# Last units of a wide attention: two result banks, a separate bank for the last turn, and a new order of small steps

## What was changed

For units 30 and 31 the values go to banks 0 and 1 and not to bank 4, and the turned heads of unit 31 go to bank 2 and not to bank 5, with no wait for the low part of unit 30. On TensorE the values of units 30 and 31 stand ahead of the turn of the heads in their step, and the network's first tokens are turned in step 33, not 34. Unit 31's output products are issued in two parts: two that need only the high part, then the one with the low part. On VectorE the weights of units 30 and 31 stand ahead of `heads_out`, the low parts of units 28 to 31 come one step later, the split of the network's first tokens comes in step 35 and not in 37, and the second half of the normalization's `scale` comes in step 31 and not in 32. ScalarE takes the network's first tokens in step 34, not 35, and behind the copy of the probabilities.

```diff
--- before.py
+++ after.py
@@ -460,6 +460,12 @@
             def output_bank(self, n):
                 return 6 + n % 2 if self.gated else 4 + n
 
+        def values_bank(n):
+            return 4 if n < 30 else n - 30
+
+        def headsT_bank(n):
+            return 5 if n < 31 else 2
+
         mlp1 = FFN(1, FM, True, ACT.Relu, "bg1", "bl1")
 
         class Experts(FFN):
@@ -1140,7 +1146,7 @@
 
                 def round_headsT(it, n):
                     act.wait_ge(headsT_done, n + 1)
-                    act.activation(headsT_hi[:, n % 2, :], bank[5][:, :], ACT.Copy).then_inc(headsT_hi_ready, 1)
+                    act.activation(headsT_hi[:, n % 2, :], bank[headsT_bank(n)][:, :], ACT.Copy).then_inc(headsT_hi_ready, 1)
 
                 def queries(it, n):
                     if n == 0:
@@ -1172,8 +1178,8 @@
                 def enter_mlp(it, n):
                     enter_halves(mlp1)
 
-                pipelined(act, [(take_tokens, (1,), 0), (enter_mlp, (0,), 35),
-                                (copy_probsT, range(32), 3), (exps, range(32), 2), (copy_own, range(32), 1),
+                pipelined(act, [(take_tokens, (1,), 0), (copy_probsT, range(32), 3),
+                                (enter_mlp, (0,), 34), (exps, range(32), 2), (copy_own, range(32), 1),
                                 (queries, range(32), 0), (evacuate_state_keys, (1,), 0),
                                 (lambda it, n: round_heads(wo1, wo_hi, 0), (2,), 0),
                                 (lambda it, n: round_heads(wq1, wq_hi, 1), (4,), 0),
@@ -1635,15 +1641,15 @@
                         pe.wait_ge(state_values_ready, 2)
                     pe.wait_ge(wide_probsT_ready, n + 1)
                     for i in range(4):
-                        m = mm(b4(4)[:, i, :], probT[:, 0, 4 * (n % 2) + i, :], iv[:, n // 16 * 4 + i, :])
+                        m = mm(b4(values_bank(n))[:, i, :], probT[:, 0, 4 * (n % 2) + i, :], iv[:, n // 16 * 4 + i, :])
                     m.then_inc(pv_done, 1)
 
                 def turn_heads(it, n):
                     pe.wait_ge(heads_ready, 4 * (n + 1))
-                    if n > 0:
+                    if 0 < n < 31:
                         pe.wait_ge(headsT_ready, n)
                     for i in range(4):
-                        t = pe.transpose(b4(5)[:, i, :], heads[:, n % 2, i, :], ident[:, :])
+                        t = pe.transpose(b4(headsT_bank(n))[:, i, :], heads[:, n % 2, i, :], ident[:, :])
                     t.then_inc(headsT_done, 1)
 
                 def output(it, n):
@@ -1654,10 +1660,17 @@
                         pe.wait_ge(attn_split, 4)
                     elif n == 16:
                         pe.wait_ge(y_copied, 1)
-                    pe.wait_ge(headsT_ready, n + 1)
-                    m = split_products(bank[6][:, :], lambda part: head_part((wo_lo, wo_hi)[part], h),
-                                       lambda part: (headsT_lo, headsT_hi)[part][:, n % 2, :],
-                                       h == 0, h == H - 1)
+                    if n < 31:
+                        pe.wait_ge(headsT_ready, n + 1)
+                        m = split_products(bank[6][:, :], lambda part: head_part((wo_lo, wo_hi)[part], h),
+                                           lambda part: (headsT_lo, headsT_hi)[part][:, n % 2, :],
+                                           h == 0, h == H - 1)
+                    else:
+                        pe.wait_ge(headsT_hi_ready, n + 1)
+                        mm(bank[6][:, :], head_part(wo_lo, h), headsT_hi[:, n % 2, :], start=False, stop=False)
+                        mm(bank[6][:, :], head_part(wo_hi, h), headsT_hi[:, n % 2, :], start=False, stop=False)
+                        pe.wait_ge(headsT_ready, n + 1)
+                        m = mm(bank[6][:, :], head_part(wo_hi, h), headsT_lo[:, n % 2, :], start=False, stop=True)
                     if h == H - 1:
                         m.then_inc(wo_done, 1)
 
@@ -1672,9 +1685,9 @@
                     transpose_half(0, iv, mlp1.entry_bank(0))
 
                 pipelined(pe, [(queries, range(32), 0), (turn_state, (0,), 0), (own_sums, range(32), 1),
-                               (output, range(32), 6), (turn_heads, range(32), 4), (turn_own, range(32), 1),
-                               (values, range(32), 3), (turn_sums, (15, 31), 7), (turn, range(32), 2),
-                               (scores, range(32), 0), (state_rest, (0,), 1), (enter_mlp, (0,), 34)],
+                               (output, range(32), 6), (values, (30, 31), 3), (turn_heads, range(32), 4),
+                               (turn_own, range(32), 1), (values, range(30), 3), (turn_sums, (15, 31), 7), (turn, range(32), 2),
+                               (scores, range(32), 0), (state_rest, (0,), 1), (enter_mlp, (0,), 33)],
                           32, 1, lambda: None)
 
             def route(weight, experts, src, at=7):
@@ -2271,7 +2284,7 @@
 
                 def low_headsT(it, n):
                     dve.wait_ge(headsT_hi_ready, n + 1)
-                    dve.tensor_tensor(headsT_lo[:, n % 2, :], bank[5][:, :], headsT_hi32[:, n % 2, :],
+                    dve.tensor_tensor(headsT_lo[:, n % 2, :], bank[headsT_bank(n)][:, :], headsT_hi32[:, n % 2, :],
                                       ALU.subtract).then_inc(headsT_ready, 1)
 
                 def maxima(it, n):
@@ -2302,7 +2315,7 @@
                     dve.wait_ge(mva_ready, n + 1)
                     dve.wait_ge(pv_done, n + 1)
                     for i in range(4):
-                        dve.scalar_tensor_tensor(heads[:, n % 2, i, :], b4(4)[:, i, :],
+                        dve.scalar_tensor_tensor(heads[:, n % 2, i, :], b4(values_bank(n))[:, i, :],
                                                  r[:, 0, 4 * (n % 4) + i:4 * (n % 4) + i + 1],
                                                  mva[:, n % 2, i, :], ALU.mult, ALU.add)\
                             .then_inc(heads_ready, 1)
@@ -2349,12 +2362,13 @@
                         dve.sem_inc(norm_tok_ready, 1)
 
                 st.close()
-                pipelined(dve, [(heads_out, range(32), 4), (weights, range(32), 3), (state_values, (0,), 2),
-                                (maxima, range(32), 1), (low_headsT, range(32), 4), (second_tokens, (0,), 2),
+                pipelined(dve, [(weights, (30, 31), 3), (heads_out, range(32), 4), (weights, range(30), 3),
+                                (state_values, (0,), 2),
+                                (maxima, range(32), 1), (low_headsT, range(28), 4),
+                                (low_headsT, range(28, 32), 5), (lambda it, n: split_input(0), (0,), 35), (second_tokens, (0,), 2),
                                 (residual, (15, 31), 7),
-                                (lambda it, n: split_input(0), (0,), 37),
                                 (statistics, (0, 2), 23), (variance, (0,), 26), (centre, (0, 2), 27),
-                                (scale, (0, 2), 30)], 32, 1, st.close)
+                                (scale, (0,), 30), (scale, (2,), 29)], 32, 1, st.close)
 
             def route(experts, biases, give=(), at=7):
```

## What the kernel has to compute

```python
def _L1_xattn_ref(state_seq, input_seq, Wk, bk, Wv, bv, Wq, bq, Wo, bo, Wg, bg, Wl, bl, Wm, bm, g1, b1, g2, b2):
    ...
    ik = input_seq @ Wk + bk
    mk = state_seq @ Wk + bk
    iv = input_seq @ Wv + bv
    mv = state_seq @ Wv + bv
    q = jnp.einsum('bmd,hdp->bhmp', state_seq, Wq) + bq[None, :, None, :]
    inp_score = jnp.einsum('bhmp,bsp->bhms', q, ik)
    self_score = jnp.sum(q * mk[:, None], axis=-1, keepdims=True)
    score = jnp.concatenate([self_score, inp_score], axis=-1)
    score = score / jnp.sqrt(jnp.asarray(p_, jnp.float32))
    attn = jax.nn.softmax(score, axis=-1)
    v_in = jnp.einsum('bhms,bsp->bhmp', attn[..., 1:], iv)
    v_self = attn[..., 0:1] * mv[:, None]
    heads = (v_in + v_self).transpose(0, 2, 1, 3).reshape(b_, m_, h_ * p_)
    attn_out = heads @ Wo + bo
    x1 = _layernorm(attn_out + state_seq, g1, b1)
    mlp = jax.nn.relu(x1 @ Wg + bg) * (x1 @ Wl + bl) @ Wm + bm
    return _layernorm(mlp + x1, g2, b2)
```

## The kernel as it stood

| what | value |
|---|---|
| time, median of 3 runs | 775.16 us (774.05 to 778.88) |
| the profiled execution's own time | 773.79 us |
| its span in the trace | 772.0 us |
| TensorE (PE) busy | 714.9 us, 93% |
| VectorE (DVE) busy | 520.0 us, 67% |
| ScalarE (ACT) busy | 459.2 us, 59% |
| GpSimd (POOL) busy | 419.8 us, 54% |
| granted TensorE clock, mean | 0.993 of full speed |

### Profiler output for the unedited kernel

One profiled execution on the slowest core, in us unless ns is written; L12 is line 12 of the kernel. 1 busy time (PEld: TensorE's weight loads), 2 busy tenths in 40 slices (PEclk: granted clock), 3 DMA queues, 4 the chain that ended last, 5 costly groups with the idle time before them and its releaser, 6 DMA issues. The chain is left out here.

```text
span 772.0 us, 14614 instructions
## 1 busy us (share of the span) xinstructions
PE 714.9 (93%) x5071; PEld 578.7 (75%) x5071; DVE 520.0 (67%) x1380; ACT 459.2 (59%) x1388; POOL 419.8 (54%) x414
## 2 busy tenths in 40 slices
PE   6989999998899999898989999979889899999896
PEld 3657887776788887776877788756668788888796
DVE  6888666676766666576656677668866266666566
ACT  3993456664877776663134777479924356666322
POOL 6875157774666644534122677467640388786311
PEclk9999999999999999999999999999999999999999
DMA  7003032220000000000004345100020332210000
GB/s 289 7 2 151 1 125 83 82 69 1 2 1 2 8 2 1 1 2 1 8 22 128 130 130 155 70 2 2 3 68 1 98 110 69 82 56 1 1 0 28
DMA packets 16360, 38.45 MB, mean 50 GB/s; under 512 B 1896, under 2 KB 6272, under 8 KB 16032
## 3 DMA queue, kind: packets, MB, share of 16 engines
q1 hardware_dynamic: 16288, 37.53, 14.7%
HBM read 36.87 MB, written 0.66 MB: 49 GB/s over the span
## 5 line engine op out<-in xcount | busy, mean ns | idle before, releaser
L1369 PE MATMUL banks<-input_hi,weights_in_lo 128*128 128x512 f32 x296 | 120.7, 408 | 6.7 <-PEq L1770 2.1
L1369 PE MATMUL banks<-input_lo,weights_in_hi 128*128 128x512 f32 x296 | 115.9, 392 | 0.0
L1369 PE MATMUL banks<-input_hi,weights_in_hi 128*128 128x512 f32 x296 | 115.7, 391 | 0.0
L1080 ACT ACTIVATE probabilities<-banks,neg_max 128x128 f32<-128x128 f32 x256 | 91.0, 465 | 12.7 <-DVE neg_max L2140 12.6
L899 POOL TENSOR_TENSOR hidden_lo<-hidden,hidden_hi 128x512 fp32r<-128x512 f32 x50 | 64.6, 1296 | 38.8 <-ACT hidden L1239 35.4
L727 POOL TENSOR_TENSOR rstd<-var_eps,neg_half 128x4 f32<-128x4 f32 x23 | 23.8, 1033 | 98.3 <-POOLq L726 85.5
L1080 ACT ACTIVATION_READ_ACCUMULATOR probabilities<-banks,neg_max 128x1 f32 x256 | 72.9, 305 | 0.0
L1369 PEld LDWEIGHTS banks<-input_hi,weights_in_lo 128*128 128x128 f32 x296 | 55.8, 189 | 21.8 <-DVE hidden_lo L2504 3.4
L906 POOL TENSOR_TENSOR hidden<-hidden,scratch 128x512 f32<-128x512 f32 x48 | 62.0, 1295 | 18.1 <-ACT hidden L1225 15.9
L1369 PE MATMUL banks<-hidden_hi,weights_out_lo 128*128 128x512 f32 x164 | 67.6, 412 | 1.5 <-POOL weights_out_lo L889 1.2
L856 POOL TENSOR_TENSOR weights_in_lo<-weights_in,weights_in_hi 128x256 fp32r<-128x256 f32 (+2 forms) x30 | 37.7, 1258 | 56.2 <-ACT weights_in_hi L1250 55.3
(11 more groups left out here) (300 smaller groups left out, 1839.7 us busy)
## 6 DMA issues: line engine op xcount, KB each, us to landing
scratch<-cw_rows SPq DMA_DIRECT2D x25, 512.0 KB, 3.7
weights_out<-w_in SPq DMA_DIRECT2D x17, 256.0 KB, 2.7
weights_in<-w_in SPq DMA_DIRECT2D x8, 512.0 KB, 3.8
weights_in<-w_in SPq DMA_DIRECT2D x9, 256.0 KB, 2.7
weights_in<-w_in SPq DMA_DIRECT2D x16, 128.0 KB, 2.2
weights_out<-w_in SPq DMA_DIRECT2D x16, 128.0 KB, 2.1
wq<-w_in SPq DMA_DIRECT2D x1, 1024.0 KB, 5.2
wo<-w_in SPq DMA_DIRECT2D x1, 1024.0 KB, 7.5
```

The lines of the kernel that those rows point to most:

```text
L1080: act.activation(prob[:, n // 2 % 2, h, :], b8(n % (2 if prune else 3))[:, i, :], ACT.Exp, bias=neg_max8[:, n % 4, i:i + 1], accum_out=z[: ...
L1369: return pe.matmul(o, l, rh, start=start, stop=stop, **kw)
```

## On the chip

The edit hardly moved the run time (-0.43%).

The kernel after takes 772.7 us (median of 20 runs, 769.77 to 774.87). The kernel before, run beside it, takes 775.6 us (median of 20 runs, 773.21 to 779.45). The ratio is 0.9957, with a 95% interval of 0.9942 to 0.9973, so by the ratio the kernel is 2.1 to 4.5 us faster, 3.3 us in the middle; the two medians differ by 2.9 us. The profiled execution of after has a span of 768.9 us.

The account below looks back on a forecast made before the run. No engine is full; the last units run as a chain through VectorE, TensorE and ScalarE. 1.45 + 0.4 - 0.1, about 1.7 us, nearly all reaches the end: 773.0 us predicted, between 770.8 and 775.4 us.

Parts of the forecast that it names:

- one shortened chain: Last attention units, VectorE, TensorE and ScalarE: overlapping links start the last turn of heads 1.45 us earlier.
- saved behind it: Behind the last low part: two of unit 31's three output products no longer wait for it, saving about 0.4 us.
- last turn starts: Turn of unit 31's heads on TensorE: starts at 349.6 after heads at 349.5, 1.45 us earlier than before.
- turn of unit 29 starts: TensorE, held by the delayed low part of unit 28 (0.69 us): comes at about 344.7, 0.2 us earlier.
- values of unit 31 end: TensorE, with the network's tokens and one output ahead of them: end at about 348.3.
- turn of unit 28 comes later by: Scaling in step 31 delays unit 28's heads by 0.6 us, of which TensorE had all but 0.1 us in hand.
- the turn of the network's tokens: TensorE, ahead of the values of unit 31: counted at 0.6 us.
- one output: TensorE, ahead of the values of unit 31: counted at 0.9 us.
- The scaling moved ahead: VectorE, step 31: pushes the heads of unit 28 back by 0.6 us, costing 0.1 us in the sum.
- The strongest counter-case: TensorE waits as late low parts and tokens ahead of unit 30's rounding cost more than early values give: 776.0 us.

Follow-up runs that it names:

- VectorE's part alone: Kernel before with only VectorE's order changed: weights of units 30 and 31 ahead of the heads, low parts of units 28 to 31 one step later; ratio 0.9998 to before.
- the one turn bank: Kernel after with the last turn of heads back in bank 5 and unit 31's output in one piece behind the low part; ratio 0.9979 to before.
- 9 products of delay: Kernel after with 9 unused products of 128 columns between the copy of the summed heads and their turn back; ratio 0.9989 to before.
- 18 products of delay: Kernel after with 18 unused products of 128 columns between the copy of the summed heads and their turn back; ratio 1.0018 to before.

## Review

### Why the prediction was right, and where its sum was off

The prediction held in direction and range: it said 773.0 us, between 770.8 and 775.4, and 772.7 us was measured. That the two differ by only 0.3 us is in part luck. The forecast gain was 1.7 us, which with 773.0 us puts the kernel before at 774.7 us. The kernel before took 775.6 us in 20 runs, 0.9 us more, and the gain was 3.3 us by the ratio (2.9 us by the medians), also more than said. The two misses cancel.

**The main cause.** The last three units of the attention run as a chain through VectorE, TensorE and ScalarE, and the change lets its links overlap. From the maximum of unit 29 to the residual behind the attention, the trace before has 23.09 us and the trace after 20.93 us: 2.16 us less, with TensorE's waits for the heads in it down from 2.6 to 0.4 us. What follows hangs on that residual. From it to the turn of the second half of the tokens for the network behind the gated one, the distance is 37.37 us before and 37.26 us after (355.48 to 392.85, and 353.72 to 390.98), and 37.24 to 37.29 us in the six changed kernels, wherever the residual stood. With the residual put back 4.05 us by unused products, the kernel took 0.6% more than after, and with it put back 2.04 us, 0.3% more, which left it 0.11% under before (0.23% under to 0.01% over).

**The new orders only work together.** The prediction counted the early values and VectorE's new order as one shortened chain, and that was right. With TensorE's part alone (values of units 30 and 31 in own banks and ahead of the turn of the heads) the stretch was 23.09 us, no shorter at all: VectorE still did the low part of a unit ahead of the next unit's heads. With the order of VectorE's weights and low parts alone changed it was 24.89 us, some 0.6 us of it from a spell of half clock: the turn then waited for the late low part and the values still waited for the turn. With both orders, but one bank for all turns and the last output in one piece, it was 22.03 us. The own banks of the values were in no run put back by themselves, nor was the scaling that was moved a step ahead.

**The bank of the last turn and the split output.** The prediction's chain had the last turn start as soon as its heads are there, and 0.4 us saved behind it by issuing two of the last three products ahead of the low part. From the last turn to the residual the traces have 4.42 us before (351.06 to 355.48) and 3.96 after (349.76 to 353.72), 0.46 less. Both undone together, the stretch grew by 1.10 us and the kernel took 0.9979 of before and not 0.9957: they are half of the gain. In that trace 0.68 us of the 1.10 lie ahead of the last turn, which waited for the low part of unit 30, and 0.42 us behind it. So the own bank is the larger part, and the prediction, whose last turn starts with its heads, holds it without a term of its own. In one bank the turn has to wait, since it would overwrite what the low part still reads. The Trainium skill, in PSUM — Partial Sum Buffer (PSUM bank collisions raise a hardware error), says that two engines on one bank and the same 32 partitions collide even at different addresses, while different banks are free of it; no run here tried the access without the wait.

**The sum was too small, 1.7 us for 2.16.** With 0.40 us taken off for the trace's late start, the steps compare so:

| step | forecast | measured |
|---|---|---|
| turn of unit 29 starts | 344.7 | 344.99 |
| values of unit 31 end | 348.3 | 348.07 |
| last turn starts | 349.6 (1.45 earlier) | 349.36 (1.70 earlier) |
| saved behind it | 0.4 | 0.46 |
| turn of unit 28 comes later by | 0.1 | 0.44 |

Two terms were mis-sized, with opposite signs. The larger is the work from the turn of unit 29 to the end of the values of unit 31: 3.6 us in the forecast, 3.08 measured. The forecast put 0.6 us for the turn of the network's tokens and 0.9 us for one output in a row, the lengths that rows give. But matmuls overlap: what one group costs the next is the distance of their starts. The tokens' turn starts at 346.29, the output at 346.65 and the values at 347.42, so the two cost 0.36 + 0.77 = 1.13 us and not 1.5. The turn of probabilities ahead of them cost 0.44 us to the next start (345.85 to 346.29), against its length of 0.60.

**The scaling moved ahead cost more than said.** The heads of unit 28 started 0.94 us later (340.05 less 0.40, against 338.71) and not 0.6: behind the 0.60 us of scaling VectorE also idled 0.33 us, as it waited until its own scaling was done before it signalled TensorE and reset the counter. The turn of unit 28 slid by 0.44 us and not by 0.1. This was the second mis-sized term, and the trace shows it pass down the chain. The product that the next maximum waits for stands behind that turn on TensorE. So the maximum of unit 31 came 0.49 us late, before:

```profile
341.14 0.69 DVE L2281 TENSOR_REDUCE row_max<-banks 128x4 f32<-128x512 f32 x1 [0.83 <-PE banks L1616]
```

and after:

```profile
342.03 0.69 DVE L2294 TENSOR_REDUCE row_max<-banks 128x4 f32<-128x512 f32 x1 [0.37 <-PE banks L1622]
```

From there VectorE ran without a gap to the end of the low part of unit 28 (345.24), which releases the turn of unit 29 at 345.39. That turn came 0.29 us later than forecast. The last turn still came 0.25 us earlier than forecast, as the shorter work behind made up for it. The sum then had 0.1 us taken off separately, which the measured 1.70 us holds already. The differences add up: 0.25 ahead of the last turn, 0.06 behind it and 0.1 for that term are the 0.41 us between 1.75 and 2.16. How much the moved scaling gives on balance is not shown, as no run puts it back alone.

**The strongest counter-case didn't come.** It was that the network's tokens, taken earlier on ScalarE, and the late low parts would make TensorE wait. After has 0.2 us of waits for a low part, and with the tokens back in their old steps the stretch was 21.09 us against 20.93.

**What stays open.** The middle of the measured gain, 3.3 us, lies 1.1 us over the 2.16 us of the stretch, but its interval (2.1 to 4.5 us) holds them. Behind the residual the trace of after is shorter by some 1.4 us more, and half of that is one spell of low clock. In the trace before TensorE fell to the lower clock level at the entry of the network after the gated one, where it has just waited 1.99 us; in the trace after, with the same wait, it didn't. The view by windows of before:

```profile
392.00:397.00 5.00, 4.15 (x21) 4.03 (x22) 1.34 (x2) 1.08 (x2) 0.57 (x1) 0.66 0.10 28
```

and of after, in the same place of the program:

```profile
390.10:395.10 5.00, 3.45 (x24) 3.11 (x25) 1.37 (x2) 1.38 (x3) 0.60 (x1) 1.00 0.08 28
```

The third figure from the end is the granted clock, 0.66 against 1.00. One group of fillers there, from the timeline, took 3.15 us before

```profile
393.31 3.15 PE L1369 MATMUL banks<-identity 128*128 128x128 f32 x14
```

and 1.73 us after:

```profile
391.44 1.73 PE L1375 MATMUL banks<-identity 128*128 128x128 f32 x14
```

From the turn ahead of these fillers to the products behind the spell it is 6.74 us before (392.85 to 399.59) and 6.02 us after (390.98 to 397.00), so the spell cost 0.72 us. Three other traces had no such spell there but one near 316 to 321 us: VectorE's part alone, the one turn bank, and 9 products of delay. The kernel after with the tokens as before had both and still kept the gain, the one with 18 products of delay had both too, and TensorE's part alone had the one at 393 us. So the spell is not tied to the new order in these traces, though with one trace of each kernel that is not shown for all runs. The other half, some 0.7 us, is not explained.

The seven changed kernels all lie lower in time than their stretch says, by some 0.5 to 2 us, and this is not explained either. They are not seven independent signs, as four of them are set against one set of runs of before and two against another. For five the stretch lies inside the interval of the time. With the tokens as before the stretch says 2.0 us and the interval begins at 2.4 us faster; with VectorE's part alone the stretch says 1.8 us slower and the interval ends at 1.2, and 0.6 us of that stretch were the low clock of one execution.

### What to carry to other kernels

Where a pipeline runs dry at its end, follow one unit through all engines and look at what stands ahead of it in each engine's order: an early product gains nothing while another engine's order still ties it to the unit before, so change both orders in one step, and where a turn then waits only for its bank to be read, give it another bank. For a group of matmuls take the distance to the next start, not its length. And judge a gain of some tenths of a per cent by a stretch between two instructions that both traces share, as whole executions scatter by more than that.

### What the runs showed of the hardware

Spells at half of the clock come and go from trace to trace in the same places of the program. The trace before has two inside the program, near 393 to 397 and 509 to 513 us, ahead of which TensorE had waited 1.99 and 4.23 us; the trace after has one, near 506 to 510 us; the one with 18 products of delay has three, near 316 to 323, 398 to 402 and 511 to 518 us. All of them also have one in their last 2.7 to 3.3 us, where TensorE is done. Over the 20 runs of after the mean granted clock ranged from 0.987 to 0.996 and the time from 774.1 us at the lowest clock to 770.6 us at the highest. The Trainium skill, in TensorE: Matmul & The Clock Gate (What's actually happening), says that the array's clock has only two levels, 1.2 and 2.4 GHz, and that the same kernel can meet the clock gate in another phase each time. The traces agree: in whole slices of 1 us inside such a spell the granted clock was 0.50 of full speed (394 to 396 us before), and 1.00 in those beyond its ends (392 and 397 us).

A transfer's landing varies too. Of the first weights (tile `weights_in`) that are brought in near 400 to 430 us, one landed 3.8 us after its issue in the trace before, and none later than 2.2 us in the trace after, as the view of that tile shows (before at 408 to 432 us, then after at 406 to 430):

```profile
DMA to landing us min/median/max: 2.2/2.4/3.8
```

```profile
DMA to landing us min/median/max: 2.1/2.2/2.2
```

The second weights (tile `weights_out`) have it the other way round in the same windows: at most 2.5 us before and 3.3 us after. So neither kernel has the faster transfers.
